# Order of the score matmuls in an attention layer: pairs of PSUM banks filled alternately, or one bank after the other

## The chip, the cores and the metric

One core of a Trainium2 chip runs the whole layer. The metric is the device time of one launch, in microseconds. The kernel before takes 264.94 us (median of 3 runs, 264.15 to 265.14).

## The reference

The layer works on x of 8 sequences, each 256 tokens by 256 features, in float32, with 16 heads of 16 features:

```
h = layernorm(x)
q, k, v = split(h @ w_qkv + b_qkv)            # per head
q, k = rotated(q), rotated(k)                 # position tables, sin and cos
logits = q k^T / 4, causal mask
x = x + softmax(logits) @ v @ w_o + b_o
scale = mean(|weight|)
w = clip(round(weight / scale), -1, 1) * scale
out = x + layernorm(x) @ w^T + bias
```

Per sequence there are 16 score matrices of 256 by 256, and the kernel computes them twice. The first time it gets them with queries on partitions, only to find each row's maximum. The second time it gets them transposed, with keys on partitions and the maximum already subtracted by extra rows of the operands, so that one exponential gives the probabilities in the form that the product with v needs.

## The kernel before, in words

The five engines run in one software pipeline over the 8 sequences. A "turn" holds the work of up to four consecutive sequences: z (layer norm and q, k projection), a (rotation, transposes, scores), b (maxima, transposed scores, exponentials, first values) and c (last values, output projection, second norm, ternary linear). Each engine's queue is written out by hand in its own `turn` function, and semaphores alone tie the queues together. Three turns open the pipeline, a loop of three passes with two turns each follows, and two turns close it. One sequence passes per turn.

A score job of one sequence is cut into 12 fills (`FILLS`). A fill is one PSUM bank of 128 by 512 float32. Heads are stored in pairs: the even head's operands lie on partitions 0 to 63 of `q_t` and `k_t`, the odd head's on partitions 64 to 127. Fill n takes heads of row group r = n % 2 and goes to bank r of `score_ps` or `scoret_ps`. A call `scores(a, m)` or `scores_t(b, m)` issues fills 2m and 2m+1, one for each row group and bank.

- `scores(a, m)`, m = 0 to 5. First a mask matmul (L871, all 128 rows, bf16) puts the causal mask into each bank. Then the products (L877, 48 rows of one row group) are added: for m = 0, 1 four products of 128 columns per bank, for m = 2 to 5 two products of 256 columns per bank. Before, the products alternate between the banks, u by u. The call waits once, until VectorE has read both banks of the earlier call (`max_done`).
- VectorE's `maxima(a, m)` (L671) reduces bank 0, then bank 1, each when its own fill has been signalled.
- `scores_t(b, m)`: products of 64 rows (L904), for m = 0, 2, 3, 5 two of 256 columns per bank, for m = 1, 4 four of 128 columns per bank. No mask. It waits once, until ScalarE has read both banks of the earlier call (`exp_done`).
- ScalarE's `exps(b, m)` (L494) turns bank 0, then bank 1 into probabilities. GpSimd's `causal` (L395) zeroes what the mask excludes, and `values` (L927) multiplies by v.

In a full turn TensorE's queue around the change is: scores(b, 4), values 2 and 3, scores(b, 5), o_transpose (L937), v_project (L807), query and key transposes (L858) with maxima_transpose (L888) and attn_project (L946) among them, xn_transpose (L773), scores_t 0, scores(a, 0), scores_t 1, qk_project 0 (L828 and L807), scores(a, 1), scores_t 2, qk_project 1, xn2_transpose (L773), scores_t 3, values 0, scores(a, 2), scores_t 4, values 1, scores(a, 3), scores_t 5, ternary_linear (L946). `busy_start` (L784) and `busy_end` (L790) are matmuls of zeros that only stand in the opening and closing turns.

Of the kernel before, what the change touches and what calls it, by code (L numbers as in the profile page):

```python
# [41 lines left out]
P = 128  # L42
B, S, D = 8, 256, 256
# [5 lines left out]
ROWS = 64  # L49
PROD = 3 * HD  # L50
# [3 lines left out]
FILLS = 3 * G  # L54
# [52 lines left out]
def wait(eng, sem, value):  # L107

    if not isinstance(value, int) or value > 0:
        eng.wait_ge(sem, value)  # L110
# [18 lines left out]
def layer_kernel(nc, x, w_qkv, b_qkv, w_o, b_o, w_f, b_f, consts, out):  # L129
    ctx = ExitStack()  # L130
    with ctx:
# [3 lines left out]
        def sem(name):  # L135
            return ctx.enter_context(nc.semaphore(name))
# [65 lines left out]
        def bank(name):  # L202
            return ctx.enter_context(nc.psum_tensor(name, [P, 512], F32))

        score_ps = [bank(f"score_ps{i}") for i in range(2)]
        scoret_ps = [bank(f"scoret_ps{i}") for i in range(2)]
# [33 lines left out]
        score_done = sem("score_done")  # L240
        max_done = sem("max_done")
# [3 lines left out]
        scoret_done = sem("scoret_done")  # L245
        exp_done = sem("exp_done")
# [28 lines left out]
        def score_fill(n):  # L275


            r, m = n % 2, n // 2
            return (r, 0, range(4 * m, 4 * m + 4), P) if m < 2 else (r, 1, range(2 * m - 4, 2 * m - 2), S)

        def scoret_fill(n):

            r, octet, m = n % 2, n // (FILLS // 2), n % (FILLS // 2) // 2
            first = 4 * octet
            return r, m % 2, (range(first, first + 2), range(first, first + 4), range(first + 2, first + 4))[m]
# [11 lines left out]
        def wait_qkt_evacuated(eng, s, n):  # L297

            copied, mine = (qkt_act, QKT_ACT) if n in QKT_ACT else (qkt_dve, QKT_DVE)
            wait(eng, copied, s.count(len(mine), mine.index(n) + 1))  # L300
# [465 lines left out]
        def _(pe):  # L766
            mm = nc.tensor.matmul
# [93 lines left out]
            def scores(a, m):  # L861

                if m == 0:
                    wait_qkt_evacuated(pe, a, 7)
                    wait_qkt_evacuated(pe, a, 5)
                n = 2 * m
                _, t, pairs, keys = score_fill(n)
                wait(pe, max_done, a.count(FILLS, n))
                for dst in score_ps:
                    diagonal = dst[:].rearrange("p (h k) -> p h k", k=keys)[:, :, keys - P:keys]  # L870
                    mm(diagonal, ident_bf[:], mask_bf[:, 0:len(pairs), :], start=True, stop=False,  # L871
                       skip_group_check=True)

                for i, u in enumerate(pairs):
                    for r, dst in enumerate(score_ps):
                        rows = slice(ROWS * r, ROWS * r + PROD)
                        last = mm(dst[:, i * keys:(i + 1) * keys], q_t[a.slot][rows, u, t * P:(t + 1) * P],  # L877
                                  k_t[a.slot][rows, u, 0:keys], start=False, stop=u == pairs[-1],
                                  skip_group_check=True)
                        if u == pairs[-1]:  # L880
                            last.then_inc(score_done, 1)

            def maxima_transpose(b):
                wait(pe, max_split, b.count(1, 1))
# [7 lines left out]
            def scores_t(b, m):  # L892


                if m == 0:
                    wait(pe, max_rows[b.slot], b.slot_count(32, 32))
                n = 2 * m
                wait(pe, exp_done, b.count(FILLS, n))
                _, t, pairs = scoret_fill(n)
                width = S - t * P  # L900
                for i, u in enumerate(pairs):
                    for r, dst in enumerate(scoret_ps):
                        rows = slice(ROWS * r, ROWS * (r + 1))
                        last = mm(dst[:, i * width:(i + 1) * width],  # L904
                                  k_t[b.slot][rows, u, t * P:(t + 1) * P],
                                  q_t[b.slot][rows, u, t * P:S], start=True, stop=True)
                        if u == pairs[-1]:
                            last.then_inc(scoret_done, 1)

            def values(b, g):  # L910

# [54 lines left out]
            def turn(z, a, b, c):  # L966
                do(first(b), busy_start, 7)
                do(b, scores, 4)
                do(c, values, 2)
                do(c, values, 3)  # L970
                do(first(a), busy_start, 4)
                do(b, scores, 5)
                do(c, o_transpose)
                do(a, v_project)
# [15 lines left out]
                do(z, xn_transpose)  # L990
                do(final(b), busy_end, 2)
                do(b, scores_t, 0)
                do(a, scores, 0)
                do(first(b), ternary_scale)
                do(final(c), busy_end, 6)
                do(final(b), busy_end, 3)
                do(first(z), busy_start, 0)
                do(final(c), busy_end, 7)
                do(first(z), busy_start, 1)
                do(b, scores_t, 1)  # L1000
                do(z, qk_project, 0)
                do(final(c), busy_end, 8)
                do(a, scores, 1)
                do(b, scores_t, 2)
                do(z, qk_project, 1)
                do(first(z), busy_start, 2)
# [54 lines left out]
```

## Time and profile before

| What | Value |
|---|---|
| Profiled execution, its own time | 265.14 us |
| Its span in the trace | 263.1 us |
| Granted TensorE clock, mean | 0.966 |
| TensorE matmul busy | 227.1 us, 86% |
| TensorE weight load busy | 161.1 us, 61% |
| VectorE busy | 181.3 us, 69% |
| ScalarE busy | 125.6 us, 48% |
| GpSimd busy | 109.7 us, 42% |
| L671 maxima, 96 instructions | 61.6 us busy, 682 ns each |
| L494 exponentials, 96 instructions | 52.5 us busy, 603 ns each |
| L877 score products, 256 instructions | 27.3 us busy, 312 ns each |
| L904 transposed products, 256 instructions | 25.2 us busy, 296 ns each |

A group's busy time counts overlapping instructions once, so 256 matmuls of 312 ns can be busy for 27.3 us only. TensorE's records overlap, because a matmul's end is modelled and the next one starts before it. The distance between two starts is therefore the better measure of what a matmul costs.

### The profile page before, as it was taken

The numbers are of one execution on the slowest core, as the hardware profiler recorded it, in microseconds if no ns is written. First come the engines' busy times: TensorE is split into PE (matmuls) and PEld (weight loads), VectorE is DVE, ScalarE is ACT, GpSimd is POOL, SyncE is SP. The second block draws the span as 40 slices with busy tenths as digits, with TensorE's granted clock in tenths as the row PEclk, the third lists the DMA queues.
The fourth block names the chain that finished last, engine by engine and source line by source line (L and its number), as shares of the span: only waits on it lengthen the run. The fifth ranks groups of instructions, "written<-read, shape, count | busy, mean of one in ns | idle before, by whom it ended". The sixth has DMA issues, their size and how long they took to land.

```text
span 263.1 us, 5737 instructions
## 1 busy us (share of the span) xinstructions
PE 227.1 (86%) x1957; PEld 161.1 (61%) x1968; DVE 181.3 (69%) x396; ACT 125.6 (48%) x244; POOL 109.7 (42%) x195
## 2 busy tenths in 40 slices
PE   0486977997999999999999999999999999879874
PEld 0146536754876687668756876687668666545533
DVE  1957776699868786888678777977797778430251
ACT  3515230847363846374637463756475544146100
POOL 2424130268038803870387138613861483076030
PEclk9999985899999999999999999999999999988997
DMA  6950000000000010001000100000000001000101
GB/s 209 280 172 0 2 1 0 5 2 2 2 5 2 1 43 5 2 0 41 4 0 0 42 2 0 10 33 2 0 22 23 0 0 39 10 0 0 42 0 40
DMA packets 6105, 6.88 MB, mean 26 GB/s; under 512 B 427, under 2 KB 5675, under 8 KB 6092
## 3 DMA queue, kind: packets, MB, share of 16 engines
q1 hardware_dynamic: 5804, 5.92, 6.9%
q10 hardware_dynamic: 288, 0.79, 0.8%
q8 instruction: 8, 0.13, 0.2%
q14 instruction: 5, 0.04, 0.1%
HBM read 4.34 MB, written 2.10 MB: 24 GB/s over the span
## 4 chain that ended last, share of the span: by engine, by line
PE 55%; DVE 27%; issue 9%; ACT 3%; POOL 2%; DMA 2%; DVEq 0%; POOLq 0%; ACTq 0%
PE c_ps L946 12%; DVE neg_max L671 9%; PE a_ps L807 8%; PE score_ps L877 7%; PE pv_ps L927 7%; PE score_ps L871 6%; PE scoret_ps L904 4%; PE a_ps L858 3%; DVE xn L547 3%; PE c_ps L773 3%; PE score_ps L858 2%; POOL rstd L387 2%; DVE x L716 2%; DVE stats L553 2%; ACT probs L494 2%
## 5 line engine op out<-in xcount | busy, mean ns | idle before, releaser
L494 ACT ACTIVATE probs<-scoret_ps 128x512 f32<-128x512 f32 x96 | 52.5, 603 | 44.6 <-PE scoret_ps L904 44.5
L671 DVE TENSOR_REDUCE neg_max<-score_ps 128x2 f32<-128x512 f32 (+1 forms) x96 | 61.6, 682 | 12.2 <-PE score_ps L877 12.0
L395 POOL TENSOR_SCALAR_AFFINE_SELECT probs<-probs 128x256 f32<-128x256 f32 (+1 forms) x96 | 46.8, 506 | 18.8 <-ACT probs L494 18.1
L385 POOL TENSOR_SCALAR rstd<-mean_var 128x2 f32<-128x2 f32 x17 | 3.3, 192 | 107.0 <-DVE mean_var L556 107.0
L871 PE MATMUL score_ps<-mask_bf,ident_bf 128*128 128x256 bf16 (+1 forms) x88 | 20.8, 312 | 9.5 <-DVE neg_max L671 7.9
L904 PE MATMUL scoret_ps<-q_t,k_t 64*128 64x256 f32 (+1 forms) x256 | 25.2, 296 | 3.7 <-ACT probs L494 3.6
L877 PE MATMUL score_ps<-k_t,q_t 48*128 48x128 f32 (+1 forms) x256 | 27.3, 312 | 0.0
L877 PEld LDWEIGHTS score_ps<-k_t,q_t 48*128 48x128 f32 x256 | 18.3, 189 | 13.9 <-issue 13.9
L927 PE MATMUL pv_ps<-probs,v 128*32 128x128 f32 (+1 forms) x512 | 26.4, 336 | 0.0
L904 PEld LDWEIGHTS scoret_ps<-q_t,k_t 64*128 64x128 f32 x256 | 18.3, 188 | 9.3 <-ACT probs L494 6.2
L485 ACT CAST q_t<-a_ps 128x512 fp32r<-128x512 f32 x16 | 9.4, 589 | 28.4 <-PE a_ps L858 28.4
L927 PEld LDWEIGHTS pv_ps<-probs,v 128*32 128x32 f32 x512 | 14.0, 111 | 8.8 <-POOL probs L395 0.6
L315 POOL TENSOR_TENSOR roped<-rope_c,rope_s 128x256 f32<-128x256 f32 x18 | 12.8, 733 | 14.1 <-DVE rope_s L642 14.1
L637 DVE TENSOR_TENSOR rope_c<-a_ps,const 128x512 f32<-128x512 f32 x18 | 12.3, 685 | 9.1 <-PE a_ps L807 9.1
L871 PEld LDWEIGHTS score_ps<-mask_bf,ident_bf 128*128 128x128 bf16 x96 | 6.0, 98 | 20.5 <-DVE neg_max L671 17.1
L729 DVE TENSOR_TENSOR xs<-c_ps,x_bias 128x512 f32 (+1 forms) x8 | 5.5, 692 | 16.6 <-PE c_ps L946 16.6
L946 PE MATMUL c_ps<-wf_t,xn_t 128*128 128x256 f32 x64 | 16.9, 411 | 0.0
L476 ACT CAST q_parts<-roped 128x512 fp32r<-128x512 f32 x16 | 10.1, 631 | 14.3 <-POOL roped L315 12.0
L547 DVE TENSOR_SCALAR xn<-xs,mean_var,rstd 128x256 f32 (+1 forms) x18 | 9.0, 541 | 10.6 <-POOL rstd L387 10.6
L512 ACT COPY o_t<-pv_ps 128x512 f32<-128x512 f32 x16 | 9.5, 592 | 14.1 <-PE pv_ps L927 14.1
L807 PE MATMUL a_ps<-wqk_h,xn_h 128*128 128x512 f32 x36 | 16.1, 448 | 0.0
L946 PE MATMUL c_ps<-wo,attn_t 128*128 128x256 f32 x64 | 15.7, 388 | 0.0
(109 smaller groups left out, 471.0 us busy)
## 6 DMA issues: line engine op xcount, KB each, us to landing
xs<-in_L_attn_x SPq DMA_DIRECT2D x8, 256.0 KB, 7.3
out_y<-xs SPq DMA_DIRECT2D x8, 256.0 KB, 2.2
wqkv<-in_L_attn_w_qkv ACTq DMA_DIRECT2D x2, 384.0 KB, 4.7
qkv_bias<-in_L_attn_b_qkv SPq DMA_DIRECT2D x1, 384.0 KB, 7.3
wo<-in_L_attn_w_o SPq DMA_DIRECT2D x1, 256.0 KB, 7.5
wf<-in_L_ffn_weight SPq DMA_DIRECT2D x1, 256.0 KB, 9.0
q_t<-max_t SPq DMA_DIRECT2D x16, 16.0 KB
const<-in_consts SPq DMA_DIRECT2D x1, 176.0 KB, 4.7
```

The source lines that it names most:

```text
L315: last = eng.tensor_tensor(dst, cos, sin, ALU.add)
L395: nc.gpsimd.affine_select(out=blk, in_=blk, compare_op=ALU.is_ge, fill=0.0, base=0, pattern=[[0, blk.shape[1]], [1, P]], channel_multiplie ...
L494: nc.scalar.activation(probs[n // 6][:, n % 6, :], scoret_ps[n % 2][:], ACT.Exp).then_inc(exp_done, 1)
L547: last = nc.vector.tensor_scalar(dst[:, t], src[t], mv[:, t, 0:1], rs[:, 1, t:t + 1], ALU.subtract, ALU.mult)
L671: nc.vector.tensor_reduce(neg_max[:, t, r, pairs.start:pairs.stop], score_ps[r][:].rearrange("p (h k) -> p h k", k=keys), AX.X, ALU.max, n ...
L807: last = mm(dst, xpart[:, c, toks], wpart[:, c, :], start=start, stop=c == C - 1 and xpart is xn_l)
L858: last = nc.tensor.transpose(dst.bitcast(F32R), parts.rearrange("p h n -> p (h n)"), ident_r[:])
L871: mm(diagonal, ident_bf[:], mask_bf[:, 0:len(pairs), :], start=True, stop=False, skip_group_check=True)
L877: last = mm(dst[:, i * keys:(i + 1) * keys], q_t[a.slot][rows, u, t * P:(t + 1) * P], k_t[a.slot][rows, u, 0:keys], start=False, stop=u == ...
L904: last = mm(dst[:, i * width:(i + 1) * width], k_t[b.slot][rows, u, t * P:(t + 1) * P], q_t[b.slot][rows, u, t * P:S], start=True, stop=True)
L927: last = mm(pv_ps[VW * i:VW * (i + 1), base + t * P:base + S], v[b.slot][:, t, 4 * g + i, :], src, start=t == 0, stop=t == 1)
L946: last = mm(c_ps[:, cols], src_t[:, c, t * P:(t + 1) * P], w[:, c, :], start=c == 0, stop=c == C - 1)
```

## The change

Both functions are turned from "one call, two banks alternately" into a loop over the two fills. In `scores` each fill has its own wait, its own mask matmul and then all its products, which all lie in the same row group. Its wait asks for one reduction less (`n - 1` for fill n, which is the reader of the same bank two fills earlier). In `scores_t` the same happens with the exponentials. The number of matmuls, their shapes and the places of the calls in the queue stay.

```
-                n = 2 * m
-                _, t, pairs, keys = score_fill(n)
-                wait(pe, max_done, a.count(FILLS, n))
-                for dst in score_ps:
+                for n in (2 * m, 2 * m + 1):
+                    r, t, pairs, keys = score_fill(n)
+                    wait(pe, max_done, a.count(FILLS, n - 1))
+                    dst = score_ps[r]
                     diagonal = ...
                     mm(diagonal, ident_bf[:], mask_bf[:, 0:len(pairs), :], start=True, ...)
-                for i, u in enumerate(pairs):
-                    for r, dst in enumerate(score_ps):
-                        rows = slice(ROWS * r, ROWS * r + PROD)
+                    rows = slice(ROWS * r, ROWS * r + PROD)
+                    for i, u in enumerate(pairs):
                         last = mm(dst[:, i * keys:(i + 1) * keys], q_t[...], k_t[...], ...)
-                        if u == pairs[-1]:
-                            last.then_inc(score_done, 1)
+                    last.then_inc(score_done, 1)
...
-                n = 2 * m
-                wait(pe, exp_done, b.count(FILLS, n))
-                _, t, pairs = scoret_fill(n)
-                width = S - t * P
-                for i, u in enumerate(pairs):
-                    for r, dst in enumerate(scoret_ps):
-                        rows = slice(ROWS * r, ROWS * (r + 1))
-                        last = mm(dst[:, i * width:(i + 1) * width],
+                for n in (2 * m, 2 * m + 1):
+                    wait(pe, exp_done, b.count(FILLS, n - 1))
+                    r, t, pairs = scoret_fill(n)
+                    width = S - t * P
+                    rows = slice(ROWS * r, ROWS * (r + 1))
+                    for i, u in enumerate(pairs):
+                        last = mm(scoret_ps[r][:, i * width:(i + 1) * width],
                                   k_t[...], q_t[...], start=True, stop=True)
-                        if u == pairs[-1]:
-                            last.then_inc(scoret_done, 1)
+                    last.then_inc(scoret_done, 1)
```

## Rows read from the trace of the kernel before

**Rows 1.** The page's busy times: us, share of the span, instructions.

```profile
PE 227.1 (86%) x1957; PEld 161.1 (61%) x1968; DVE 181.3 (69%) x396; ACT 125.6 (48%) x244; POOL 109.7 (42%) x195
```

**Rows 2.** Busy time by stretch: length, PE, PEld, DVE, ACT, POOL, clock, DMA share.

```profile
27.00:53.00 26.00, 22.07 (x139) 15.03 (x141) 17.60 (x38) 8.89 (x18) 4.55 (x8) 0.80 0.01 3
53.00:79.44 26.44, 23.70 (x230) 17.33 (x231) 22.74 (x52) 15.02 (x30) 12.44 (x22) 1.00 0.01 2
...
131.53:157.52 25.99, 24.81 (x236) 18.40 (x237) 20.50 (x46) 14.82 (x30) 12.82 (x23) 1.00 0.03 11
...
209.60:235.60 26.00, 22.92 (x198) 14.70 (x198) 16.20 (x34) 9.67 (x19) 12.10 (x20) 0.99 0.04 12
```

**Rows 3.** Chain that ended last, one period: start us, us, what.

```profile
131.53 1.21 DVE neg_max L671 x2
...
152.68 0.31 PE a_ps L858 x4
...
155.90 0.70 POOL rstd L387
...
157.52 1.20 DVE neg_max L671 x2
```

**Rows 4.** Timeline of TensorE around scores(a, 1): start us, us, what, idle before.

```profile
132.04 0.40 PE L807 MATMUL a_ps<-wqk_h,xn_l 128*128 128x512 f32 x1
132.78 0.60 PE L871 MATMUL score_ps<-mask_bf,ident_bf 128*128 128x512 bf16 x2 [0.34 <-DVE neg_max L671]
133.31 0.66 PE L877 MATMUL score_ps<-k_t,q_t 48*128 48x128 f32 x8
133.81 0.45 PE L904 MATMUL scoret_ps<-q_t,k_t 64*128 64x256 f32 x4
```

**Rows 5.** Timeline of TensorE around scores(a, 2) and scores(a, 3).

```profile
136.89 0.86 PE L927 MATMUL pv_ps<-probs,v 128*32 128x256 f32 x16
137.68 0.39 PE L871 MATMUL score_ps<-mask_bf,ident_bf 128*128 128x256 bf16 x2
138.00 0.50 PE L877 MATMUL score_ps<-k_t,q_t 48*128 48x256 f32 x4
138.34 0.56 PE L904 MATMUL scoret_ps<-q_t,k_t 64*128 64x128 f32 x8
...
139.88 0.39 PE L871 MATMUL score_ps<-mask_bf,ident_bf 128*128 128x256 bf16 x2 [0.20 <-DVE neg_max L671]
```

**Rows 6.** The same timeline, 137.99 to 138.05: the second mask matmul alone.

```profile
137.80 0.27 PE L871 MATMUL score_ps<-mask_bf,ident_bf 128*128 128x256 bf16 x1
```

**Rows 7.** Timeline of TensorE, scores(b, 5) and what follows it.

```profile
145.29 0.50 PE L877 MATMUL score_ps<-k_t,q_t 48*128 48x256 f32 x4
145.72 0.66 PE L937 MATMUL c_ps<-const,o_t 128*128 128x128 f32 x4
```

**Rows 8.** Timeline of v_project, weight loads (PEld) and matmuls of all 128 rows.

```profile
146.77 0.28 PE L807 MATMUL a_ps<-wv_l,xn_h 128*128 128x256 f32 x1
146.77 0.19 PEld L807 LDWEIGHTS a_ps<-wv_h,xn_l 128*128 128x128 f32 x1
146.88 0.28 PE L807 MATMUL a_ps<-wv_h,xn_l 128*128 128x256 f32 x1
```

**Rows 9.** Timeline of VectorE, maxima(a, 2).

```profile
138.54 1.29 DVE L671 TENSOR_REDUCE neg_max<-score_ps 128x2 f32<-128x512 f32 x2 [1.06 <-PE score_ps L877]
```

**Rows 10.** Waits of TensorE in the whole span: us, times, longest.

```profile
PE score_ps L871 <- DVE neg_max L671: 7.9, 17, 1.4
```

**Rows 11.** Waits of TensorE from 131.53 to 157.52.

```profile
PE score_ps L871 <- DVE neg_max L671: 0.5, 2, 0.3
```

**Rows 12.** Waits of TensorE from 27 to 53.

```profile
PE score_ps L871 <- DVE neg_max L671: 2.8, 2, 1.4
```

**Rows 13.** Waits of TensorE from 53 to 79.44.

```profile
PE score_ps L871 <- DVE neg_max L671: 2.1, 3, 0.8
```

**Rows 14.** Waits of TensorE from 209.6 to 235.6.

```profile
PE scoret_ps L904 <- ACT probs L494: 1.4, 2, 1.2
```

## The prediction

> **What bounds the kernel now.** I read the busy times first. TensorE is busy for 86% of the span and no other engine for more than 69% [rows 1]. Cut by stretch, the middle of the run is a repeated period of 26.0 us: from 79.44 to 209.60 there are five like the one shown, with TensorE busy for 24.81 us of 25.99 and VectorE for 20.50 [rows 2]. The reader should see that only about 1.2 us of a period is idle on TensorE. So whatever lengthens TensorE's queue by more than that must lengthen the period. The opening and closing stretches are looser (22.07, 23.70 and 22.92 us busy).
>
> The chain of waits agrees for most of a period but not for all of it. It leaves TensorE at the end of key transposes (152.68 + 0.31), goes over VectorE and GpSimd through residual and second norm, and comes back through the two maxima at 157.52 to 158.72 [rows 3]. This leg is 5.7 us and holds the only place where TensorE could have slack. Last come the waits: over the whole span the mask matmul waited for VectorE 17 times, 7.9 us in all [rows 10], but only 0.5 us of that lies in a regular period [rows 11]. The rest is in the opening: 2.8 and 2.1 us [rows 12, 13].
>
> **What the change takes away.** It takes away two things. One is the alternation of row groups. The four 256-column products of scores(a, 2) go from 138.00 to the next start at 138.34, which is 0.34 us for four [rows 5]. In v_project one 256-column matmul of all rows costs 0.11 to 0.12 us from start to start [rows 8]. The first product stands 0.1 us longer because its weights are loaded in the open, and two steps of 0.12 make up the rest. So four products pass in the time of two: an even and an odd head run side by side. The same holds for eight 128-column products in 0.50 us (133.31 to 133.81) [rows 4], about 0.16 + 3 x 0.11. With all products of a fill in one row group there is no partner, and each takes a step for itself.
>
> The other thing is the wait for both banks. A pair of reductions takes 1.29 us [rows 9], so the first fill of a call can start about 0.64 us earlier where TensorE waits for VectorE.
>
> **What it adds on TensorE, 256-column calls (m = 2 to 5).** Before: from first mask to next work 137.68 to 138.34 is 0.66 us. The second mask starts at 137.80 [rows 6] and the products at 138.00, so one mask with the pause behind it costs 0.20. Leaving the products for work on all rows costs 0.43 (145.29 to 145.72) [rows 7] instead of 0.34, thus a pause of 0.09. After: fill 0 is mask 0.20, two products one by one 0.34, pause 0.09 = 0.63, since fill 1 again begins with a mask over all rows. Fill 1 is 0.54 or 0.63 by what follows. The call is 1.17 against 0.66, or 1.26 against 0.75: +0.51 us. Four calls: +2.04.
>
> **128-column calls (m = 0, 1).** Before: 132.78 to 133.81 is 1.03 us, of which the two masks (0.53) are 0.22 and 0.31 with the pause [rows 4]. (A mask of 512 columns is 0.22 here by the 0.11 to 0.12 of 256 columns, doubled.) After: 0.31 + 0.50 + about 0.05 (the pause starts behind a 128-column stream, half as long) and 0.31 + 0.50, 1.67 in all: +0.64. Two calls: +1.28.
>
> **Transposed calls.** No mask stands between the fills. In the order A0 B0 A1 B1 the last product of the even group and the first of the odd group may run side by side, as pairs do now. That leaves three steps instead of two in the 256-column calls (+0.115) and seven instead of four in the 128-column calls (+0.33). Four and two of these: +1.12. For the same reason the odd group's last product can run beside the next even-group product at six borders of a turn (scores 0 to 3 followed by scores_t, and scores_t 1 and 2 followed by the bias matmul L828): -0.11 each, -0.66. No row of before shows a same-group run followed by the other group. The bounds are no overlap (twelve times 0.11, +1.3 a period) and all of it. I take all, since now the odd product starts with the even one at every pair.
>
> The sum is 2.04 + 1.28 + 1.12 - 0.66 = 3.8 us of TensorE a period.
>
> **What is given back.** TensorE's idle time goes away, since it will be the late one everywhere. Counted by starts: the projection at 132.04 with its step of 0.23 would have let scores(a, 1) start at 132.28 instead of 132.78, 0.50 [rows 4]. Before 139.88 it is 0.20 by the row, 0.26 by starts [rows 5]. The others of a period, before L888 and before scores_t 1, are about 0.35 and 0.45. The sum is about 1.6, against 1.2 by busy time [rows 2]. I take 1.6, since a modelled end hides some of each gap.
>
> Is VectorE then late anywhere? Scores(a, 2) now signals fill 0 about 0.1 us sooner after its start than the pair did, and fill 1 0.5 later, while the reduction of fill 0 takes 0.64. So maxima follow TensorE without a gap. In the leg through residual and second norm everything is moved by what moved the key transposes. From there TensorE has three calls that are part of the change (scores_t 0, scores 0, scores_t 1), +0.9 net, and it idles 0.95 us there now (0.45 and 0.50). The first reduction, which is all that scores(a, 1) now needs, is done 0.6 us earlier than the pair. So TensorE arrives last, by about 0.6 us. One small new wait appears: the second query transpose waits for the values' copy on VectorE, about 0.1, which starts later relative to TensorE because maxima(b, 5) end later. Behind it stand all other transposes.
>
> Net: 3.8 - 1.6 + 0.1, about 2.2 us a period, and five periods give +10.8.
>
> **The edges.** From 53 to 79.44 VectorE is busy 22.74 us (it also makes the ternary weights) and TensorE idles 2.7 [rows 2]. I take +3.8 - 2.7 = +1.1. From 27 to 53 there are seven score calls, 3 x 0.64 + 4 x 0.51 = 4.0 us at the full clock, and two of them run at the half clock (the stretch has 0.80 on average), which I put at 0.3 more. Against it stand 2.8 us of waiting for VectorE that go away [rows 2, 12]: +1.5. From 209.60 to 235.60 the period's sum holds until the maxima, +2.0. After that scores_t runs against ScalarE alone, with waits of 1.4 us [rows 14]. Here the single waits help, because TensorE refills bank 0 while ScalarE reads bank 1: -1.0 for the rest.
>
> Total: 10.8 + 1.1 + 1.5 + 2.0 - 1.0 = +14.4. The profiled execution took 265.14 us with a span of 263.1. That gives 279.5. The median is 264.94, 0.2 lower, so I say 279.3.
>
> **Rivals.**
> - *No overlap at any change of group.* If the hardware pairs only what is issued pair by pair, the twelve steps of 0.11 stay: +1.3 a period, about 7 periods: 288. For it: every overlap that the trace shows is of neighbours. Against it: a neighbour pair is also all that the border needs.
> - *Loads that are not hidden in one row group.* In v_project the next load starts at 146.77, with the matmul of 146.77, and the next matmul comes at 146.88 [rows 8]. So a load beside a stream of the same rows costs nothing there, and my steps of 0.115 rest on it. If that fails for the half arrays, each second product of a 256-column fill bares a load of 0.1, 16 times a period: +1.6, some 7 periods, 290. The Trainium skill (TensorE: Matmul & The Clock Gate, Part 3: Packing small matmuls) says that a weight load overlaps a running matmul only where the row group differs. By that rule this rival would be the forecast; the trace disagrees at 128 rows.
> - *The half clock of the opening goes away.* The 27 to 53 stretch runs at 0.80 mean, 1.2 instead of 2.4 GHz for a part, after TensorE had idled up to 1.4 us for VectorE [rows 2, 12]. With TensorE busier there it could stay at 2.4 GHz. 0.2 x 26 = 5 us of full-speed work is lost at most, about half of it on the path: 276.
> - *Faster.* The side-by-side running is only how the starts are recorded and costs TensorE nothing when undone. Then the earlier waits are pure gain: at most the 7.9 us of rows 10, some 6 in practice: 259. It decides if the added TensorE time is below the 1.6 us of idle. Against it: whatever comes after the pairs also starts early (138.34), which an artefact could not do.
> - *No change.* The leg over VectorE and GpSimd sets the period and 3.8 us fit beside it: 265. Against it: TensorE idles only 1.2 us in a period.
>
> **How the numbers follow.** Forecast 0.60, no overlap at borders 0.16, half clock gone 0.10, bare loads 0.05, faster 0.05, no change 0.04. This kernel's measurement can tell about 0.5% from no change. Faster 0.05, same 0.04, slower 0.91. The forecast's own spread is 273 to 285 (0.4 a period either way, and the edges). 272 to 288 leaves out the bare loads, the two cases on the other side and little more.
>
> **What would show it.** Right: periods of about 28.2 us; L877 and L904 with more busy time at the same count, by some 0.3 to 0.4 us a call for the former; a pause of about 0.2 before each second mask; the waits of L871 for VectorE nearly gone in the middle; TensorE busy beyond 27.5 us a period; exponentials at 231 to 240 closer together. Wrong: periods below 27 (a step costs less than 0.11, or two fills run side by side across the mask); above 29 (borders or loads bare); the chain running through VectorE in most of a period; a half clock in the middle.

## The result and the profile after

The changed kernel takes 274.81 us (median of 4 runs, 272.09 to 277.71) against 265.04 us for the kernel before (4 runs). The ratio is 1.031, with a 95% interval from 1.024 to 1.039. So it is slower, by some 8 us. Here and below a median is of all executions of a kernel and a ratio of the undisturbed ones alone, so the two can differ. A second set of runs gave 275.79 us (271.82 to 277.53) and 1.038 (1.032 to 1.045). The forecast was 279.3.

The page of the kernel after, busy times and the head of the chain of waits:

```profile
PE 254.3 (92%) x1968; PEld 182.3 (66%) x1968; DVE 178.1 (65%) x396; ACT 124.5 (45%) x244; POOL 108.6 (39%) x195
...
PE 83%; DVE 9%; DMA 2%; POOL 2%; ACT 1%; issue 1%; POOLq 0%; SPq 0%
```

TensorE has 27 us more busy time than in [rows 1] with the same matmuls, in a span that is 12.6 us longer. Matmuls that no longer lie beside each other fill more busy time, so busy time is not what they cost. The chain is now TensorE's for 83% of the span. Its waits in the whole span show the other side (us, times, longest):

```profile
PE scoret_ps L900 <- ACT probs L494: 0.4, 1, 0.4
...
PE score_ps L871 <- DVE neg_max L671: 0.3, 1, 0.3
```

The 7.9 us of [rows 10] have become 0.3. This sign of the prediction came true.

To see where the time went, I cut both spans at the first bias matmul (L828) of a turn, once at about 78 us and once five turns later. Columns as in [rows 2]. First the kernel before:

```profile
0.00:78.29 78.29, 57.98 (x438) 40.56 (x443) 55.69 (x122) 33.80 (x67) 24.79 (x50) 0.93 0.18 57
78.29:208.52 130.23, 124.42 (x1179) 92.36 (x1183) 102.56 (x225) 74.68 (x145) 64.24 (x111) 1.00 0.04 12
208.52:263.10 54.58, 44.76 (x348) 28.17 (x348) 23.10 (x49) 17.15 (x32) 20.68 (x36) 0.93 0.05 16
```

Then the kernel after:

```profile
0.00:80.48 80.48, 66.61 (x439) 45.97 (x440) 55.99 (x122) 33.59 (x67) 23.59 (x50) 0.98 0.17 56
80.48:218.36 137.88, 137.80 (x1186) 103.72 (x1184) 99.24 (x225) 73.60 (x145) 64.06 (x111) 1.00 0.03 11
218.36:275.70 57.34, 49.88 (x354) 32.64 (x352) 22.86 (x49) 17.32 (x32) 20.90 (x36) 0.91 0.04 15
```

The five regular periods took 130.2 us and take 137.9, 1.53 us more each, and TensorE is idle for 0.1 us in all of them. The rest is +2.2 in the opening and +2.8 in the closing turns.

Timeline of TensorE in the kernel after, scores(a, 2) and scores_t(b, 4):

```profile
143.03 0.28 PE L871 MATMUL score_ps<-mask_bf,ident_bf 128*128 128x256 bf16 x1
143.24 0.50 PE L875 MATMUL score_ps<-k_t,q_t 48*128 48x256 f32 x2
143.67 0.28 PE L871 MATMUL score_ps<-mask_bf,ident_bf 128*128 128x256 bf16 x1
143.88 0.38 PE L875 MATMUL score_ps<-k_t,q_t 48*128 48x256 f32 x1
143.89 0.44 PE L900 MATMUL scoret_ps<-q_t,k_t 64*128 64x128 f32 x2
144.10 0.28 PE L875 MATMUL score_ps<-k_t,q_t 48*128 48x256 f32 x1
144.17 0.61 PE L900 MATMUL scoret_ps<-q_t,k_t 64*128 64x128 f32 x6
144.71 0.86 PE L922 MATMUL pv_ps<-probs,v 128*32 128x256 f32 x16
```

The first three rows are the forecast almost to the digit: mask to products 0.21, two products one by one with the way back to a mask 0.43, 0.64 a fill against 0.63. The next four rows are not the forecast. The transposed products of the even group start 0.01 us after the first product of the odd group of scores, while another odd product, queued ahead of them, has not begun. I had let only the last product overlap. What follows both calls shows the effect. In the kernel before, it starts at 138.83, 1.15 us after the first mask at 137.68 [rows 5]:

```profile
138.83 0.86 PE L927 MATMUL pv_ps<-probs,v 128*32 128x256 f32 x16
```

After the change these two calls take from 143.03 to 144.71, 1.68 us. That is +0.53, where the forecast had 0.51 + 0.33 - 0.11 = 0.73.

The first fill of a 128-column call, scores(a, 0), runs from mask to mask in 0.91 us, where the forecast said 0.86:

```profile
133.90 0.39 PE L871 MATMUL score_ps<-mask_bf,ident_bf 128*128 128x512 bf16 x1
134.22 0.66 PE L875 MATMUL score_ps<-k_t,q_t 48*128 48x128 f32 x4
134.81 0.39 PE L871 MATMUL score_ps<-mask_bf,ident_bf 128*128 128x512 bf16 x1
```

The transposed fills go beside each other as well. Timeline around scores_t(b, 3), cut to 141.79 to 141.83 and to 142.00 to 142.03:

```profile
141.80 0.39 PE L900 MATMUL scoret_ps<-q_t,k_t 64*128 64x256 f32 x2
...
141.80 0.51 PE L900 MATMUL scoret_ps<-q_t,k_t 64*128 64x256 f32 x4
```

Two matmuls start at 141.80 and two more by 142.03, although the queue now holds the two of bank 0 and then the two of bank 1. The next work starts 0.43 us after the first, as before the change.

### The profile page after: what moved, and what is told of

It reads as the page before. It is cut to its first block, busy times and chain, and to the rows that moved or that the text cites. A ratio compares the mean times of both kernels' runs of the same rounds, so it can differ in the third digit from the quotient of the medians.

```text
span 275.7 us, 5793 instructions
## 1 busy us (share of the span) xinstructions
PE 254.3 (92%) x1968; PEld 182.3 (66%) x1968; DVE 178.1 (65%) x396; ACT 124.5 (45%) x244; POOL 108.6 (39%) x195
## 4 chain that ended last, share of the span: by engine, by line
PE 83%; DVE 9%; DMA 2%; POOL 2%; ACT 1%; issue 1%; POOLq 0%; SPq 0%
PE a_ps L807 16%; PE score_ps L875 15%; PE c_ps L941 12%; PE pv_ps L922 9%; PE score_ps L871 8%; PE scoret_ps L900 7%; PE a_ps L858 4%; PE score_ps L858 3%; PE c_ps L773 3%; DVE xn L547 2%; DMA xs<-in_L_attn_x 2%; PE c_ps L932 2%; PE a_ps L828 1%; PE score_ps L790 1%; PE a_ps L773 1%
## 5 line engine op out<-in xcount | busy, mean ns | idle before, releaser
L671 DVE TENSOR_REDUCE neg_max<-score_ps 128x2 f32<-128x512 f32 (+1 forms) x96 | 62.8, 684 | 14.6 <-PE score_ps L875 14.5
L875 PE MATMUL score_ps<-k_t,q_t 48*128 48x128 f32 (+1 forms) x256 | 53.0, 307 | 0.0
L875 PEld LDWEIGHTS score_ps<-k_t,q_t 48*128 48x128 f32 x256 | 35.4, 185 | 16.5 <-issue 9.8
L900 PE MATMUL scoret_ps<-q_t,k_t 64*128 64x256 f32 (+1 forms) x256 | 37.3, 306 | 0.4 <-ACT probs L494 0.4
L871 PE MATMUL score_ps<-mask_bf,ident_bf 128*128 128x256 bf16 (+1 forms) x96 | 30.7, 319 | 0.7 <-DVE neg_max L671 0.3
L900 PEld LDWEIGHTS scoret_ps<-q_t,k_t 64*128 64x128 f32 x256 | 27.2, 192 | 5.2 <-issue 3.0
L871 PEld LDWEIGHTS score_ps<-mask_bf,ident_bf 128*128 128x128 bf16 x96 | 9.3, 96 | 15.6 <-issue 6.4
L941 PE MATMUL c_ps<-wf_t,xn_t 128*128 128x256 f32 x64 | 18.7, 444 | 0.0
L807 PE MATMUL a_ps<-wqk_h,xn_h 128*128 128x512 f32 x36 | 17.7, 491 | 0.0
L941 PEld LDWEIGHTS c_ps<-wf_t,xn_t 128*128 128x128 f32 x64 | 13.8, 225 | 3.3 <-ACT xn_t L507 0.3
```

What stands on the lines that cost most here:

```text
L671: nc.vector.tensor_reduce(neg_max[:, t, r, pairs.start:pairs.stop], score_ps[r][:].rearrange("p (h k) -> p h k", k=keys), AX.X, ALU.max, n ...
L807: last = mm(dst, xpart[:, c, toks], wpart[:, c, :], start=start, stop=c == C - 1 and xpart is xn_l)
L900: last = mm(scoret_ps[r][:, i * width:(i + 1) * width], k_t[b.slot][rows, u, t * P:(t + 1) * P], q_t[b.slot][rows, u, t * P:S], start=True ...
L941: last = mm(c_ps[:, cols], src_t[:, c, t * P:(t + 1) * P], w[:, c, :], start=c == 0, stop=c == C - 1)
```

## The experiments

Two theories stood against each other. O: the row groups run side by side whatever their order in the queue, and the price of the change is, in each call, the second switch between masks over all rows and products over half of them. F: the prediction's, where a fill behind another overlaps by one step only. The period between the first bias matmuls of two turns is the measure that separates them best, since a span also moves with the places of the half clock (last part of this section). Each fence with a period shows one row of busy time by stretch, with the columns of [rows 2]. In the kernel before the same cut gives 25.97 to 26.11 us, 26.05 in the mean; in the changed kernel the mean is 27.58. The bounds of each stretch are two such matmuls.

**Both masks first, one group after the other.** Only the loops over products are exchanged, in the kernel before:

```
-                for i, u in enumerate(pairs):
-                    for r, dst in enumerate(score_ps):
+                for r, dst in enumerate(score_ps):
+                    for i, u in enumerate(pairs):
```

> The kernel before, with only the order of the products in scores changed: both masks and the one wait stay, but all products of the even group are queued before those of the odd group. No mask lies between them. Theory O (the two row groups run side by side whatever their order in the queue, as the transposed fills of the changed kernel do, so the whole cost of the change is the second switch of mode around each mask): no more than 0.5% from before, 264 to 266 us, period 26.0, products of the two groups starting within 10 ns of each other. Theory F (the prediction's: only the last product of one group and the first of the other overlap, one step of 0.11 more in a 256-column call and three in a 128-column call): +1.1 us of TensorE a period, less what lies in waits, 268 to 272 us.

Measured 265.77 us against 266.17 us for the kernel before on that chip, ratio 1.0065 (1.0006 to 1.0124). The stretch of one period:

```profile
104.75:130.74 25.99, 25.04 (x241) 18.49 (x239) 20.51 (x45) 14.99 (x29) 12.74 (x23) 1.00 0.04 12
```

Scores(a, 1) and the start of what follows it in the timeline, then a cut of it from 133.67 to 133.70:

```profile
133.67 0.67 PE L877 MATMUL score_ps<-k_t,q_t 48*128 48x128 f32 x8
134.17 0.46 PE L904 MATMUL scoret_ps<-q_t,k_t 64*128 64x256 f32 x4
...
133.67 0.34 PE L877 MATMUL score_ps<-k_t,q_t 48*128 48x128 f32 x2
```

The period is the old one. That alone would not decide, since a period has about 1 us of idle time in which theory F's 1.1 us could hide. The rows decide: the eight products take 0.50 us to the next start, as in [rows 4], where F asks for three steps of 0.11 more. Two products start together at 133.67 (their two records fill 0.34 us in all), though three others of the even group are queued between them. F falls. The 0.65% in the runs' ratio (0.06% to 1.2%) is a little above the 0.5% that theory O allowed. The five periods do not show it (130.22 us against 130.23), so it lies in the opening or closing turns and was not traced to a cause.

**Only scores changed.** The change of `scores`, without that of `scores_t`.

> Only scores is changed, scores_t keeps its pairs and its one wait. Theory O: nearly the whole cost of the change is here, about 3.0 us of TensorE a period against 1.2 to 1.6 of idle time given back: 272 to 275 us, within 1 us of the full change. Theory F: the transposed calls carried 1.1 us a period of the cost, so this is lower than a full change at 279 would be, by about 1 us a period, and well below the measured full change: 266 to 269 us.

Measured 274.65 us (273.21 to 275.11), ratio 1.030 (1.024 to 1.037).

```profile
108.11:135.71 27.60, 27.58 (x240) 20.74 (x240) 19.86 (x45) 14.72 (x29) 12.62 (x23) 1.00 0.03 11
```

This is the whole loss: 27.59 us in the mean of five periods against 27.58 with both edits, and TensorE has no idle time here in which a cost could hide. The edit of `scores_t` adds nothing to it.

**Only scores_t changed.**

> Only scores_t is changed, scores keeps its pairs. Theory O: the fills run side by side as before, TensorE gets no more work, and the earlier start helps a little where it waits for ScalarE (0.3 us a period, 1.4 us in the closing turns): 262 to 265 us, a version that may beat the kernel before. Theory F: 1.1 us of TensorE a period more, 0.3 to 0.5 of it hidden: 268 to 271 us.

Measured 265.08 us (262.36 to 267.76), ratio 0.9945 (0.990 to 0.999).

```profile
107.50:133.59 26.09, 25.22 (x238) 19.00 (x240) 20.51 (x45) 15.04 (x30) 12.82 (x23) 1.00 0.04 12
```

The period is unchanged. The small gain is outside of it. In this trace the closing stretch takes 53.6 us (211.69 to the end at 265.30) against 54.58 before, and TensorE's wait for ScalarE in it falls from 2.0 us to 0.4, which fits an earlier start of scores_t there [rows 14]. The granted clock of the stretch differs too (0.97 against 0.93), so what the waits alone are worth stays open.

**The full change with the old waits.**

```
+                wait(pe, max_done, a.count(FILLS, 2 * m))
                 for n in (2 * m, 2 * m + 1):
                     r, t, pairs, keys = score_fill(n)
-                    wait(pe, max_done, a.count(FILLS, n - 1))
...               # the same in scores_t with exp_done
```

> The full change in the order of masks and products, but each call waits once for both banks, as before. It separates the price of the order from the gain of the earlier waits. If the earlier waits gave back most of the idle time (1.6 us a period by the prediction), this is up to 1 us a period slower than the full change: 275 to 279 us. If TensorE is so late that both banks are free anyway at most calls (in the changed kernel it waits 0.3 us in all for VectorE), the waits are worth little and this is within 2 us of the full change: 273 to 275 us. I lean to the second, with a few tenths at scores(a, 1).

Measured 281.38 us (275.53 to 283.75) beside 266.17 for the kernel before. No interval of the ratio was had, and its times scatter by 8 us, so only the period is used.

```profile
113.79:141.81 28.02, 27.73 (x241) 20.74 (x239) 19.96 (x45) 14.72 (x29) 12.70 (x23) 1.00 0.03 11
```

I leaned to "worth little", and the period says 0.5 us (28.06 in the mean against 27.58). So the order of masks and products costs 2.0 us a period, and the earlier waits take 0.5 of it back. The idle time here is 0.3 us. Most of the idle time of the kernel before vanishes because TensorE is late, and not because it waits for less.

**The two groups of scores swapped.** To see how far the engine looks past work that is blocked, the full change got one different line:

```
-            r, m = n % 2, n // 2
+            r, m = 1 - n % 2, n // 2
```

> The changed kernel with the two groups of scores swapped: fill 0 of a call takes the odd group and bank 1, fill 1 the even group and bank 0. So the last fill of scores and the first of the following scores_t now share a row group, and only the second fill of scores_t is in the other one. Theory O1 (each row group takes its next instruction only when the queue's head reaches it; a blocked head blocks both): the border overlap is lost at four borders of a turn, 0.1 to 0.4 us each: period 28.2 to 28.8, 278 to 285 us. Theory O2 (the engine looks past a blocked instruction of one group): the odd fill of scores_t runs beside the end of scores, most of the overlap stays: period 27.5 to 27.9.

Measured 282.43 us (279.16 to 284.42), ratio 1.055 (1.046 to 1.064). Four of the five periods take 28.18 to 28.21 us; the other one is told below.

```profile
106.93:135.14 28.21, 28.19 (x241) 21.09 (x239) 19.88 (x46) 14.72 (x29) 12.53 (x23) 1.00 0.03 11
```

The timeline at the second fill of scores(a, 1) and scores_t(b, 2) behind it:

```profile
109.71 0.39 PE L871 MATMUL score_ps<-mask_bf,ident_bf 128*128 128x512 bf16 x1
110.03 0.55 PE L875 MATMUL score_ps<-k_t,q_t 48*128 48x128 f32 x3
110.31 0.38 PE L900 MATMUL scoret_ps<-q_t,k_t 64*128 64x256 f32 x1
110.42 0.27 PE L875 MATMUL score_ps<-k_t,q_t 48*128 48x128 f32 x1
```

The period is 0.6 us longer, at the low end of what O1 said, but the timeline shows some of O2. The second fill's transposed product (odd group) starts at 110.31, together with the third even product of scores. The last even product of scores and the two of the first transposed fill are ahead of it in the queue and start later. One step earlier, with four ahead of it, it had not started. Its wait for ScalarE was not what held it, since the last exponential before it was done at 108.22. Two other places of this period agree: with three ahead the odd product starts at once (117.85), with five and with four ahead it does not (115.26, 115.48), and with three it does (115.61). So in this kernel the engine looks past three waiting matmuls of the other group and not past four. No fill has more than four products, so theory O, "whatever their order", is shown within that bound only. The border overlaps of the full change are worth at least the 0.6 us.

The period from 163.33 to 193.06 takes 29.73 us, with a granted clock of 0.94, though TensorE is busy for 29.71 of it. So a stretch at the half clock came here without idle time in the trace.

**Without masks, before and after.** Both kernels without the 96 mask matmuls of scores; the products then begin with `start=True`. The first pass leaves out the causal mask, so maxima are taken over all keys of a fill.

> The kernel before without the 96 mask matmuls of scores (left out: the causal mask of the first pass, so that each row's maximum is taken over all keys of the fill). The masks take 0.32 us in a 256-column call and 0.53 us in a 128-column call, 2.3 us of TensorE a period; some switches of mode stay. Theory: TensorE is the bound, the idle time of 1.6 us a period stays or grows a little, since VectorE now is nearer: period 24.0 to 25.0, 248 to 257 us.

> The changed kernel without the 96 mask matmuls of scores (left out: the causal mask of the first pass, so that each row's maximum is taken over all keys of the fill). Theory O (the cost of the change is only the second mask with its two switches of mode; products of the two groups run side by side): without masks the order costs nothing, so this is within 1 us of the kernel before without masks, and its period is at most equal to it. Rival (one bank after the other costs TensorE by itself, the masks only spread it): still some 1 us a period slower than the kernel before without masks.

The kernel before without masks took 268.08 us (264.53 to 273.87), ratio 1.003 (0.998 to 1.008). The changed kernel without masks took 256.35 us (254.79 to 257.35), ratio 0.962 (0.956 to 0.969). Two stretches of the former, then one of the latter:

```profile
105.05:129.70 24.65, 23.18 (x228) 17.84 (x227) 19.90 (x45) 14.90 (x29) 12.72 (x23) 1.00 0.04 13
129.70:157.09 27.39, 26.18 (x228) 19.85 (x227) 19.99 (x45) 14.87 (x29) 12.94 (x23) 0.88 0.03 11
```

```profile
127.73:151.95 24.22, 23.80 (x226) 18.99 (x226) 20.33 (x45) 14.69 (x29) 12.82 (x23) 1.00 0.04 12
```

Without masks the changed kernel has the shorter period, by 0.4 us at full clock; the next experiment tells whether by its order or by its waits. Take the masks away and the loss is gone: this is the other half of the evidence for O. But O had also said that the two would be within 1 us of each other, and they are 12 us apart, mostly by the half clock told next. My range for the kernel before without masks (248 to 257) missed, although its period of 24.65 at full clock is within what I gave. TensorE idles 1.5 us there, and from 129.70 on every period holds a stretch at the half clock (0.88 in the mean, 1.2 instead of 2.4 GHz for a part). Such a period takes 2.7 us more, which is more than the masks cost (26.05 less 24.65, 1.4 us).

**Without masks, changed order, old waits.**

> The changed kernel without masks (left out: the causal mask of the first pass) and with one wait for both banks per call, as before. It differs from the version without masks and with single waits (256.35 us, period 24.2 to 24.3, full clock in the middle) by the waits alone, and from the kernel before without masks (268.08 us, periods of 24.7 at full clock and 27.4 with a stretch at half clock) by the order of products alone. Theory W (the single waits keep TensorE supplied; the order is without effect): like the kernel before without masks, period 24.6 to 24.8, idle 0.5 to 0.8 us at the wait for ScalarE, half-clock stretches in the middle, 260 to 270 us. Theory Q (the order matters): period 24.3 and full clock, 256 to 258 us.

Measured 265.8 us (262.64 to 276.61), ratio 0.995 (0.991 to 0.999).

```profile
127.23:151.97 24.74, 23.20 (x228) 17.89 (x227) 19.89 (x45) 14.87 (x29) 12.89 (x23) 1.00 0.04 12
151.97:179.31 27.34, 26.16 (x228) 19.89 (x227) 19.98 (x45) 14.89 (x29) 12.79 (x23) 0.88 0.03 11
```

Theory W holds, though it had put the idle time at 0.5 to 0.8 us: it is 1.5. With one wait for both banks the period is the same 24.7 whatever the order, and the half clock is back. With the single waits the idle time is 0.4 us, and the five periods of the middle have the full clock. That less idle time is what kept it is not shown: periods at 24.65 and 24.74 had 1.5 us of idle time and the full clock.

**A version that beats both: single waits without the extra switch.** The changed `scores_t`, and in `scores` both masks first, each behind its own wait, with the products in pairs:

```
-                wait(pe, max_done, a.count(FILLS, n))
-                for dst in score_ps:
+                for r, dst in enumerate(score_ps):
+                    wait(pe, max_done, a.count(FILLS, n + r - 1))
                     diagonal = ...
                     mm(diagonal, ...)
```

> The kernel with the changed scores_t and, in scores, both masks first and the products paired, but a wait of its own for each mask. The single waits then cost no extra switch. Theory: the first mask starts 0.64 us earlier where TensorE waits for VectorE, but the products still need both banks, so only one mask (0.12 or 0.22 us) is gained at about two of six calls: period 25.7 to 26.0, 0 to 2 us below the kernel with only scores_t changed. Rival: the masks change the array back and the pause is only moved: period 26.0.

Measured 261.67 us (260.45 to 264.84), ratio 0.982 (0.976 to 0.988). The stretch of one period:

```profile
104.48:130.16 25.68, 25.29 (x239) 19.13 (x240) 20.42 (x45) 14.94 (x29) 12.81 (x23) 1.00 0.04 12
```

Scores(a, 1) in its timeline:

```profile
106.51 0.39 PE L871 MATMUL score_ps<-mask_bf,ident_bf 128*128 128x512 bf16 x1
107.11 0.39 PE L871 MATMUL score_ps<-mask_bf,ident_bf 128*128 128x512 bf16 x1 [0.21 <-DVE neg_max L671]
107.43 0.66 PE L877 MATMUL score_ps<-k_t,q_t 48*128 48x128 f32 x8
```

The first mask now passes while VectorE still reads bank 1, and only the second waits. The period falls by 0.4 us to 25.64 in the mean, a little below the range that I gave (25.7 to 26.0), and the whole kernel gains more than the 0 to 2 us that I expected over the one with only scores_t changed. The 1.8% is the gain of both edits together; the kernel with only scores_t changed has 0.5%. Of the kernels with the first pass complete, this is the fastest.

**The full change once more.**

> The full change once more, to see how much of its time depends on where the half-clock stretches fall. Theory: the periods repeat to 0.02 us (27.57) whatever the execution, and all scatter between executions (272 to 278 us so far) lies before 80 us and in the closing turns, with the place of the half clock. Rival: the period itself varies.

The profiled execution took 271.82 us, the one shown above 277.71.

```profile
0.00:77.39 77.39, 61.62 (x435) 44.01 (x440) 55.66 (x122) 33.58 (x67) 24.18 (x50) 0.98 0.18 58
77.39:215.25 137.86, 136.18 (x1180) 103.71 (x1184) 99.32 (x225) 73.62 (x145) 64.19 (x111) 1.00 0.03 11
215.25:269.90 54.65, 47.07 (x352) 30.77 (x352) 22.90 (x49) 17.13 (x32) 20.81 (x36) 0.96 0.05 16
```

The middle is equal to 0.02 us in two executions. Its busy time is 1.6 us smaller here only because records are missing: a gap of 0.32 us stands in each period before products whose mask matmul has no record. The 5.8 us between them lie in the opening (3.1) and the closing turns (2.7). In the closing turns the granted clock differs, 0.96 against 0.91. In the opening the first projections take nearly twice as long in the one shown above; both rows are from the chain of waits, first of this execution, then of the one above:

```profile
14.14 1.60 PE a_ps L807 x6
```

```profile
14.54 2.86 PE a_ps L807 x6
```

The six matmuls of the first took 1.60 us in the kernel before's profile as well. This scatter comes with the execution, and it is why this document argues by periods.

## Why the prediction was right or wrong

The direction was right, and so was the main cost: the second switch in each score call, on an engine with little idle time. One step of the mechanism failed, the overlap in the transposed calls. The size was off: +14.4 us forecast against some 8 by the ratio and 10 by the medians, with a middle that grew by 7.6 us instead of 10.8. The sum itself has a slip, since its net of a period is 3.78 - 1.6 + 0.1 = 2.28, and five of these are 11.4 and not 10.8.

That the time lies in the range of 272 to 288 is in part luck. The measured median of 274.81 is nearer to the rival with 276 than to the forecast, and an execution with undisturbed edges took 271.82. What tells forecast and rival apart is the period: 27.58 us, between the 28.2 that I called right and the 27 below which I called it wrong.

- *What bounds the kernel.* Right. Idle TensorE time was the slack, and with more work on TensorE the chain became TensorE's. The leg over VectorE and GpSimd did not hold the period.
- *256-column calls.* The terms of a fill were right: 0.64 measured for 0.63. Scores(b, 4), with nothing behind it that can run beside it, takes 1.27 us from first mask to next work (148.86 to 150.13) against 0.74 (142.71 to 143.45), +0.53 for +0.51.
- *128-column calls.* A fill took 0.91 us for 0.86; I had halved the pause behind the shorter stream, and it is as long as behind the other. The second fill runs beside the transposed products that follow. The extra switch around a mask is the cost, as the versions with both masks first and without masks show.
- *Transposed calls.* This is the step that failed. I added 1.12 us a period for three steps instead of two and seven instead of four. Measured it is zero: the period with only scores changed is 27.59, with both changed 27.58, and with only scores_t changed 26.04 against 26.05. I wrote that no row shows a same-group run followed by the other group, bounded it between no overlap and one step each, and did not consider that the whole fill could run beside the other. My bound was too narrow on the side of the gain.
- *Borders of calls.* The size was about right, though by another path than one step each. I took 0.11 at each of six borders, 0.66. With the groups swapped the period grows by 0.6, and some overlap remains there.
- *The new wait before the second query transpose.* It does not show in a regular period, so the 0.1 us of the sum is not there. The waits of TensorE name VectorE's copy of the values twice in the whole span, 0.8 us, both before 47 us; in the kernel before it is once, 0.5 us.
- *What is given back.* I gave 1.6 us a period, and that was about right. By distances between starts, my estimate of what the change adds to TensorE's queue is 3.0 us where I forecast 3.8: +0.53 for each of the four 256-column calls, with the transposed call that follows two of them, +0.46 and +0.43 for the two 128-column calls with what follows them up to the first projection, +0.01 for scores_t 3. The period grew by 1.53, so 1.5 us went into idle time. Most of the idle time is absorbed by lateness, and the earlier waits give 0.5 back (28.06 against 27.58); I had not separated the two.
- *Edges.* Forecast +2.6 before 79 us, measured -0.9 and +2.2 in two executions. In the closing stretch forecast +1.0, measured +0.1 and +2.8. The profiled execution of before had its long stretch at the half clock in the opening (0.80 in [rows 2]); both executions of the change had a mean of 0.98 up to there. So the long stretch of that rival did go away. But neither its cause nor its worth is shown: the kernel with both masks first, whose TensorE has as much work as before, had no such stretch either in its profiled execution (1.00 up to 78.67 us), and its opening was no shorter (78.67 us against 78.29), as its first six projections took 2.86 us instead of 1.60.
- *Rivals.* "No overlap at any change of group" and "loads that are not hidden in one row group" were both on the wrong side: products of one group follow each other in 0.11 us with their loads, and the overlap of the transposed fills is larger than I took. "Faster" named concurrency as an artefact; the experiments show it is real, but that the order in the queue does not set it within the bound seen. A product of 128 columns takes the same step of 0.11 us as one of 256, so its load may well stand in the open; that is not shown by an experiment, and my sum used the measured step.

The Trainium skill (TensorE: Matmul & The Clock Gate, Part 3: Packing small matmuls) states that matmuls start and end in strict queue order. The trace here does not agree: the transposed product at 143.89 starts before the product of scores at 144.10 that is queued ahead of it. Had I gone by that rule I would have stayed with my overlap of one step, and it is the one that was too small.

## What to carry to other kernels

Where two row groups work on separate banks, don't count products by their order in the queue: count what each group has to do, and then the switches to work over all rows (here 0.2 us for a 256-column mask matmul with its pause and 0.1 on the way back). That held here with up to three matmuls of the other group ahead in the queue. Put all full-array work of a call together, and give each bank its own wait. In this kernel single waits without the extra switch gave 1.8%, while the same waits bought with an extra switch cost 3.1%. A kernel with less work can also run more of its time at the half clock, as the one without masks did, so a removal of work should be judged with the granted clock beside it.

## What the runs showed of the hardware that was not expected

- Row groups of the array start matmuls out of queue order, past up to three waiting matmuls of the other group (143.89 before 144.10; 110.31 before 110.42), and in the places seen not past four.
- A product that stands right behind its partner in the queue starts with it. With three others between them both still start within 0.02 us (133.67).
- Removing 96 matmuls from the kernel before made it no faster (1.003): three of its five periods hold a stretch at the half clock and take 27.39 us instead of 24.65. TensorE idled 1.2 us in the former and 1.5 us in the latter. The changed kernel without masks, with 0.4 us idle, kept the full clock in the middle (24.22). The kernel with the groups swapped, with almost no idle time, lost it in one period of five (29.73).
